# A decoder block: swapped operands of a narrow projection in the mixer, and another order around the transposition bank in attention

**Profile.** The page is one execution under the profiler, slowest core; times in us unless marked ns, Lnnn a source line. Parts: engine busy times, 40 slices in busy tenths (PEclk is TensorE's granted clock), DMA queues, the critical chain, the costliest instruction groups (busy, mean ns, idle before and its releaser), DMA issues. The chain is left out here.

```text
span 3082.6 us, 42614 instructions
## 1 busy us (share of the span) xinstructions
PE 2828.9 (92%) x15456; PEld 2176.4 (71%) x15456; DVE 1590.5 (52%) x2633; ACT 1013.0 (33%) x2345; POOL 567.5 (18%) x532
## 2 busy tenths in 40 slices
PE   7999999999997999999999588988898886999998
PEld 5777777777765777877787466666666655777765
DVE  6787687787674222222221476766776672221122
ACT  6244334333314222212221354444444433222221
POOL 0542453353250100000000011111111110000000
PEclk9999999999998999999999799998999898999999
DMA  3101101101005100111101310111011005112111
GB/s 122 47 10 41 41 0 41 41 0 41 28 7 173 55 29 26 54 54 54 54 0 41 127 42 17 45 48 54 20 41 48 34 28 165 45 41 82 41 41 41
DMA packets 85274, 148.02 MB, mean 48 GB/s; under 512 B 3824, under 2 KB 17776, under 8 KB 85200
## 3 DMA queue, kind: packets, MB, share of 16 engines
q1 hardware_dynamic: 85200, 147.03, 13.7%
HBM read 113.46 MB, written 33.55 MB: 48 GB/s over the span
## 5 line engine op out<-in xcount | busy, mean ns | idle before, releaser
L1202 ACT ACTIVATE at_pr<-at_sc,at_nm 128x256 f32<-128x256 f32 x512 | 236.1, 479 | 251.6 <-DVE at_nm L1349 233.3
L72 PE MATMUL gm_ps<-gm_u_hi,gm_gu_hi 128*128 128x512 f32 (+1 forms) x704 | 279.2, 397 | 4.2 <-DVE gm_gu_lo L157 4.2
L948 DVE TENSOR_TENSOR gm_m_lo<-gm_m,gm_m_hi 128x512 fp32r<-128x512 f32 (+1 forms) x88 | 60.9, 692 | 425.8 <-ACT gm_m_hi L875 425.8
L73 PE MATMUL gm_ps<-gm_u_lo,gm_gu_hi 128*128 128x512 f32 (+1 forms) x704 | 280.2, 398 | 0.0
L74 PE MATMUL gm_ps<-gm_u_hi,gm_gu_lo 128*128 128x512 f32 (+1 forms) x704 | 278.2, 395 | 0.0
L1515 PE MATMUL at_pt<-at_cols,at_pr 128*128 128x128 f32 x1024 | 167.0, 287 | 119.1 <-DVE at_pT L1355 114.4
L72 PE MATMUL mx_ps<-mx_u_hi,mx_win_hi 128*128 128x512 f32 x576 | 240.0, 417 | 7.1 <-DVE mx_xdt L478 6.2
L1515 PEld LDWEIGHTS at_pt<-at_cols,at_pr 128*128 128x128 f32 x1024 | 120.7, 144 | 177.7 <-DVE at_pT L1355 107.0
L73 PE MATMUL mx_ps<-mx_u_lo,mx_win_hi 128*128 128x512 f32 x576 | 235.0, 408 | 0.0
L74 PE MATMUL mx_ps<-mx_u_hi,mx_win_lo 128*128 128x512 f32 x576 | 233.5, 405 | 0.0
L1355 DVE COPY at_pT<-at_pt 128x512 f32<-128x512 f32 x256 | 175.5, 686 | 105.3 <-PE at_pt L1515 101.7
(11 more groups left out here) (264 smaller groups left out, 6262.8 us busy)
## 6 DMA issues: line engine op xcount, KB each, us to landing
mx_xf<-in_x SPq DMA_DIRECT2D x8, 1024.0 KB, 7.5
mx_xr<-in_x SPq DMA_DIRECT2D x8, 1024.0 KB, 5.9
h_scratch<-mx_xr SPq DMA_DIRECT2D x8, 1024.0 KB, 5.0
gm_hf<-h_scratch SPq DMA_DIRECT2D x8, 1024.0 KB, 8.1
gm_xr<-in_x SPq DMA_DIRECT2D x8, 1024.0 KB, 7.2
gm_r<-h_scratch SPq DMA_DIRECT2D x8, 1024.0 KB, 6.1
x_scratch<-gm_r SPq DMA_DIRECT2D x8, 1024.0 KB, 5.1
at_xf<-x_scratch SPq DMA_DIRECT2D x8, 1024.0 KB, 7.3
```

What stands on the lines that cost most here:

```text
L72: nc.tensor.matmul(out, l_hi, r_hi, start=first, stop=False)
L73: nc.tensor.matmul(out, l_hi, r_lo, start=False, stop=False)
L948: V.tensor_tensor(m_lo[j % 2][0:n, :], m[j % 2][0:n, :], m_hi[j % 2][0:n, :].bitcast(F32), ALU.subtract).then_inc(s["ml"], 1)
L1202: A(pr[h][:, t, :], SC[h][:, SEQ * t:SEQ * t + SEQ], ACT.Exp, bias=nm[:, 4 * n + h, t:t + 1], accum_out=sums[:, 2 * b + t, 4 * g + h:4 * g ...
```

**Old kernel.**

| what | value |
| --- | --- |
| time, median of 3 (lowest to highest) | 3084.33 us (3083.51 to 3084.49) |
| the profiled execution: time, span | 3084.36 us, 3082.6 us |
| busy TensorE / VectorE / ScalarE / GpSimd | 2828.9 / 1590.5 / 1013.0 / 567.5 us |
| mean granted TensorE clock | 0.954 |
| mixer, 141 to 920 us: TensorE busy, granted clock | 769.69 us, 0.96 |
| attention, 1760 to 2540 us: TensorE busy, granted clock | 655.83 us, 0.93 |
| attention, 1760 to 2540 us: VectorE / ScalarE / GpSimd busy | 543.59 / 343.81 / 121.89 us |
| TensorE's transposes of probabilities wait for VectorE's copy | 114.4 us, 55 times, longest 7.3 us |

**Reference program.**

```python
x = layernorm(x + mixer_and_mlp(x))          # stages "mx" and "gm"
x = layernorm(x + cross_attention(x, ctx))   # stage "at"
x = layernorm(x + quantised_mlp(x))          # stage "qm"

# in the mixer (16 heads of 64, state 128):
zxbcdt = rmsnorm(x) @ in_proj_w.T            # z 1024 | x, B, C 1280 | dt 16 columns
xBC = silu(causal_conv4(xBC) + conv_b)
dt = softplus(dt + dt_bias)
dA = exp(dt * -exp(A_log))
h = h * dA + dt * B * x;  y = h . C          # per step

# in attention (16 heads of 32):
p = softmax(q @ k.T / sqrt(32));  out = (p @ v) @ Wo.T + bo
```

**Modification.** In the mixer the dt projection takes the 16 weight columns as stationary operand and the 512 tokens as moving one; ScalarE copies the 16 x 512 result to SBUF, and four transposes bring it back to tokens on partitions, into the same bank, behind the first convolution projection. The selector and the transposed decays get 128 rows instead of 32, the others zero. In attention VectorE empties PT after head 2 ahead of the second `take` of a step; the statistics are dealt over steps 3 and 4 as one and three, ahead of `invert`; the copy of the transposed inverse sums (`take_rT`) goes from VectorE to ScalarE; ScalarE splits the context one place earlier; and GpSimd makes two of the four low parts of the context after `residual_rstd` instead of before it.

```diff
 # mixer
-        sel = sb("sel", [2 * NH, NH], F32R)
+        sel = sb("sel", [P, NH], F32R)
-        daT = sb("daT", [2 * NH, NT], F32R)
+        daT = sb("daT", [P, NT], F32R)
...
 # mixer, ScalarE, main
+                act.wait_ge(s["dtp"], i + 1)
+                at(act, s["acc"], 7 * i)
+                A(sq[0:NH, :], MISC[0:NH, :], ACT.Copy).then_inc(s["dtc"], 1)
+                tap(i, 0)
                 act.wait_ge(s["nab"], i + 1)
                 A(d["ee"], d["nab"], ACT.Exp).then_inc(s["ee"], 1)
-                tap(i, 0)
...
 # mixer, VectorE: two memsets to zero (sel, daT) at the start, and
-                dve.wait_ge(s["dtp"], i + 1)
+                dve.wait_ge(s["dtt"], i + 1)
...
 # mixer, TensorE
-                T.matmul(BC[h % 2][:, :], sel[:, h:h + 1].to_broadcast([2 * NH, P]), daT[:, :], start=True, stop=True).then_inc(s["bc"], 1)
+                T.matmul(BC[h % 2][:, :], sel[:, h:h + 1].to_broadcast([P, P]), daT[:, :], start=True, stop=True).then_inc(s["bc"], 1)
...
-                for t in range(TT):
-                    for k in range(KD):
-                        last = mm3(nc, MISC[:, NH * t:NH * t + NH], u_hi[:, k, P * t:P * t + P], u_lo[:, k, P * t:P * t + P],
-                                   win_hi[:, k, E_DT:DIP], win_lo[:, k, E_DT:DIP], k == 0, k == KD - 1)
+                for k in range(KD):
+                    last = mm3(nc, MISC[0:NH, :], win_hi[:, k, E_DT:DIP], win_lo[:, k, E_DT:DIP],
+                               u_hi[:, k, :], u_lo[:, k, :], k == 0, k == KD - 1)
                 last.then_inc(s["dtp"], 1)
-                for n in range(4):
+                conv_in(i, 0, (s["dtc"], i + 1))
+                for t in range(TT):
+                    last = T.transpose(MISC[:, NH * t:NH * t + NH], sq[0:NH, P * t:P * t + P], ident[0:NH, 0:NH])
+                last.then_inc(s["dtt"], 1)
+                for n in range(1, 4):
                     conv_in(i, n)
...
 # attention, ScalarE, main (take_rT is new here, as it was on VectorE)
                     exp(i, n, 0)
+
+                    if n == 0 and not step_0(i):
+                        take_rT(i - 1, HG - 1)
+                    elif n % 2 == 0 and n > 0:
+                        take_rT(i, n // 2 - 1)
                     exp(i, n, 1)
...
+                    if more and n in CTX:
+                        split_c(i + 1, CTX[n][0])
                     exp(i, n, 3)
                     if more and n in TURN:
                         split_u(i + 1, TURN[n][1])
                     if more and n in CTX:
-                        split_c(i + 1, CTX[n][0])
+                        split_c(i + 1, CTX[n][1])
...
-                    if more and n in CTX:
-                        split_c(i + 1, CTX[n][1])
 # attention, GpSimd, main
                 if more:
-                    for k in range(KD):
-                        context_low(i + 1, k)
+                    context_low(i + 1, 0)
+                    context_low(i + 1, 1)
                 out_low(i, 0)
                 if not step_0(i):
                     residual_rstd(nc, pool, s, i - 1, mv, var, rstd, eps, mhalf)
+                if more:
+                    context_low(i + 1, 2)
+                    context_low(i + 1, 3)
                 out_low(i, 1)
 # attention, VectorE, main
                     row_max(i, n, 3)
-                    if n == 0 and not step_0(i):
-                        take_rT(i - 1, HG - 1)
-                    elif n % 2 == 0 and n > 0:
-                        take_rT(i, n // 2 - 1)
-                    elif more and n in TURN:
+                    if more and n in TURN:
                         split_u(i + 1, TURN[n][0])
...
-                    if n % 2 == 1:
-                        invert(i, n // 2)
-                    if has(i, 2 * n + 1, more):
-                        take(i, 2 * n + 1)
                     if not step_0(i):
                         if n == 3:
-                            for t in range(3):
+                            statistics(i - 1, 0, before(i, 5) + 1)
+                        elif n == 4:
+                            for t in range(1, 4):
                                 statistics(i - 1, t, before(i, 5 + t) + 1)
-                        elif n == 4:
-                            statistics(i - 1, 3, before(i, 8) + 1)
                             gather(i - 1)
                         elif n == 5:
                             normed(i - 1)
+                    if n % 2 == 1:
+                        invert(i, n // 2)
                     take_pT(i, n, 2)
+                    if has(i, 2 * n + 1, more):
+                        take(i, 2 * n + 1)
```

More of the change, by code:

```diff
@@ L190, in stage_mixer @@
     with ExitStack() as ctx:
-        dve_0 = su.stage(smalls=2, dves=6)
+        dve_0 = su.stage(smalls=2, dves=8)
         def sb(name, shape, dt=F32):
@@ L245, in stage_mixer @@
                      lambda n: n % KI if n < IN_PIECES else KI + n % TT)
-        names = ("xf xr st sq r0 r un T uhi ulo dtp in G dat bc zp xt y out ss a nab ee u ln c rec c2 sp dt dta da dah dal "
+        names = ("xf xr st sq r0 r un T uhi ulo dtp dtc dtt in G dat bc zp xt y out ss a nab ee u ln c rec c2 sp dt dta da dah dal "
                  "dac tap cv sl Ge z xd sc M t g gs glo acc sse rg h1").split()
@@ L311, in first @@
                 act.wait_ge(su.small, su.smalls)
-                act.wait_ge(su.dve, dve_0 + 4)
+                act.wait_ge(su.dve, dve_0 + 6)
                 A(a_neg[:, :, :], a_log, ACT.Exp).then_inc(su.act, 1)
@@ L439, in first @@
                 V.memset(ones[:, :], 1.0).then_inc(su.dve, 1)
+                V.memset(sel[:, :].bitcast(F32), 0.0).then_inc(su.dve, 1)
+                V.memset(daT[:, :].bitcast(F32), 0.0).then_inc(su.dve, 1)
                 dve.wait_ge(su.small, su.smalls)
                 V.tensor_scalar(a_log, a_log, 85.0, None, ALU.min).then_inc(su.dve, 1)
-                V.tensor_copy(sel[:, :], sel_f[:, :]).then_inc(su.dve, 1)
+                dve.wait_ge(su.dve, dve_0 + 5)
+                V.tensor_copy(sel[0:2 * NH, :], sel_f[:, :]).then_inc(su.dve, 1)
                 wt.low(dve, KD)
@@ L512, in main @@
                 if step_0(i):
-                    dve.wait_ge(su.dve, dve_0 + 6)
+                    dve.wait_ge(su.dve, dve_0 + 8)
                 V.tensor_tensor(d["dta"], d["dt"], a_neg[:, :, :], ALU.mult).then_inc(s["dta"], 1)
@@ L525, in main @@
                 at(dve, s["bc"], NH * i)
-                V.tensor_copy(daT[:, :], Y[0:2 * NH, :]).then_inc(s["dac"], 1)
+                V.tensor_copy(daT[0:2 * NH, :], Y[0:2 * NH, :]).then_inc(s["dac"], 1)
                 dve.wait_ge(s["dac"], 3 * i + 1)
                 for b in range(2):
-                    V.memset(daT[:, SEQ * b:SEQ * b + 1].bitcast(F32), 0.0).then_inc(s["dac"], 1)
+                    V.memset(daT[0:2 * NH, SEQ * b:SEQ * b + 1].bitcast(F32), 0.0).then_inc(s["dac"], 1)
                 for n in range(4, NCONV - 1):
@@ L593, in first, with project @@
                     turn(i, k)
-            def project(bank, e):
+            def project(bank, e, also=None):
                 for k in range(KD):
+                    if also is not None and k == KD - 1:
+                        pe.wait_ge(*also)
                     last = mm3(nc, bank[:, :], win_hi[:, k, e:e + P], win_lo[:, k, e:e + P],
@@ L599, in project, with conv_in @@
                 return last
-            def conv_in(i, n):
+            def conv_in(i, n, also=None):
                 if step_0(i) and n % 4 == 2:
@@ L607, in conv_in @@
                     at(pe, s["h1"], TT * i)
-                project(CB[n], E_X + P * CH[n]).then_inc(s["in"], 1)
+                project(CB[n], E_X + P * CH[n], also).then_inc(s["in"], 1)
             def z_in(i, c):
@@ L629, in spread @@
                     if step_0(i):
-                        pe.wait_ge(su.dve, dve_0 + 5)
+                        pe.wait_ge(su.dve, dve_0 + 7)
                     pe.wait_ge(s["dac"], 3 * i + 3)
@@ L667, in main @@
                 at(pe, s["xd"], KI * i)
-                for t in range(TT):
-                    for k in range(KD):
-                        last = mm3(nc, MISC[:, NH * t:NH * t + NH], u_hi[:, k, P * t:P * t + P], u_lo[:, k, P * t:P * t + P],
-                                   win_hi[:, k, E_DT:DIP], win_lo[:, k, E_DT:DIP], k == 0, k == KD - 1)
-                last.then_inc(s["dtp"], 1)
-                for n in range(4):
+                for k in range(KD):
+                    last = mm3(nc, MISC[0:NH, :], win_hi[:, k, E_DT:DIP], win_lo[:, k, E_DT:DIP],
+                               u_hi[:, k, :], u_lo[:, k, :], k == 0, k == KD - 1)
+                last.then_inc(s["dtp"], 1)
+                conv_in(i, 0, (s["dtc"], i + 1))
+                for t in range(TT):
+                    last = T.transpose(MISC[:, NH * t:NH * t + NH], sq[0:NH, P * t:P * t + P], ident[0:NH, 0:NH])
+                last.then_inc(s["dtt"], 1)
+                for n in range(1, 4):
                     conv_in(i, n)
```

(11 more changed lines are left out.)

**Forecast.** The prediction took TensorE to set the pace in both changed stages, mixer and attention. From 3084 us it subtracted 39 us (mixer) and 57 us (attention), giving 2988 us, range 2950 to 3030 us.

**Outcome.** Run time went down by 4.4%.

| what | before | after |
| --- | --- | --- |
| time, median of 4 (lowest to highest) | 3083.93 us (3083.51 to 3084.49) | 2946.94 us (2944.89 to 2947.87) |
| ratio, 95% interval | | 0.9557 (0.9542 to 0.9572) |
| span of the profiled execution | 3082.6 us | 2943.1 us |
| mean granted TensorE clock | 0.954 | 0.973 |
| TensorE's transposes of probabilities wait for VectorE's copy | 114.4 us | 48.4 us |

The kernel is 137 us faster, against a forecast of 96 us. In the trace, the last reduction of the mixer begins at 860.67 us instead of 917.37 us, 57 us sooner, and the first scores of attention to the last take 689.7 us instead of 770.9 us, 81 us less; the two other stages keep their lengths within 2 us.

A forecast was written before the change was run, and what follows sets the result against it.

The forecast's parts named there:

- The dt projection, 5.3 us a tile, 39 us: Mixer: swapping the operands turns 48 matmuls (7.2 us) into 12 (2.8 us) plus four transposes; about 39 us in all.
- The feared case: dt matmuls stay at the lower clock (gain 10 us), later projection-bank release stalls 56 steps (42 us): 3116 us; slower 0.03.
- The padding to 128 rows costs two memsets, once: Mixer: padding to 128 rows was counted only as two memsets, done once, with no gain.
- The longest wait, 7.25 us: Attention: with statistics moved behind rstd and the bank's copy ahead of the q remainder, about 5 us go.
- The 4.05 us wait: Attention: this TensorE wait for VectorE's copy out of the transposition bank loses about 2.5 us a tile.
- a little: Attention: some of the low clock after the long waits is regained, within 9 us a tile; no size of its own.
- The two reasons given: For the 4.05 us wait: two of three statistics move on, and the copy passes a residual; about 2.5 us.
- its three waits: Attention, per tile: 7.25 us wait loses about 5 us, 4.05 us wait about 2.5; the next step saves 0.5.
- Other waits will grow: Attention: growth of other waits was the reason to take 57 us instead of 63 us.
- seven full tiles: Attention: the gain of 9 us a tile was counted for seven tiles, 63 us.
- ScalarE has room for the copies of the inverse sums: Attention: ScalarE was said to have room for these copies of 0.7 us.

**Why the prediction had the sign right and the size too small.**

The forecast was 2988 us, made of 39 us in the mixer and 57 us in attention; measured were 2946.94 us, 57.0 us in the mixer and 80.0 us in attention. The main cause of the gain is that TensorE, which sets the pace, stands still less in attention, because VectorE empties the transposition bank sooner: with the end of VectorE's step alone put back into the old order (the emptying of a projection bank and three of the statistics ahead of the copy) the kernel took 2996.65 us, 49.7 us more (36.8 us in one of its four runs, in which the granted clock stayed higher). Of the 41 us by which the forecast fell short, 16.6 us are a term that it put at nothing (the padding to 128 rows), 1.4 us are the dt projection, and 23.0 us are attention, where a full tile lost 12.65 us instead of 9 us.

- **The dt projection, 5.3 us a tile, 39 us: right.** The twelve wide matmuls take 2.77 us instead of 7.2 us, and the clock behind them is 1.00 instead of 0.52. The swap was not taken back by itself: the rest of the mixer's gain, 57.0 less the 16.6 us of the next point, is 40.4 us. With the padding taken back and the swap kept, each of the last seven tiles takes 34.2 us from the last reduction of the tile before to its first spread, where it was 39.2 or 40.8 us. The feared case, that 16 weight columns leave the clock low, didn't come.
- **"The padding to 128 rows costs two memsets, once": this step failed.** Padding the spread's operands from 32 to 128 rows was read as bookkeeping and is worth 16.6 us: with the two operands alone cut back to 32 rows the kernel took 2963.56 us. Around a pair of matmuls of 32 rows, between matmuls of 128 rows, TensorE lost 0.38 us in one turn of the head loop (8.49 against 8.11 us), and it was in the trace of before: 0.59 us from the start of four transposes to the start of the spread, which is now 0.41 us. The Trainium skill, TensorEngine Tiling (Array Packing), section Key Properties, says that a change of the tiling mode drains TensorE. The trace agrees for a change of rows. For a change of the weight columns it differs from place to place: 0.23 us from start to start from 16 to 128 columns (762.34 to 762.57), the same as between two matmuls of one shape, but 0.33 us where matmuls with 64 columns follow one with 128 (324.33 to 324.66, both in the kernel after).
- **The longest wait, 7.25 us, would lose about 5 us: nearly right, by a mechanism that was only half seen.** It lost 4.5 us. The 3.59 us that VectorE's normalisation waited for GpSimd's rstd were put down to GpSimd's order. With this order alone put back, that wait was 3.34 us and the kernel took 2959.76 us, 12.8 us more. But with the end of VectorE's step and GpSimd's order both old the kernel took 3009.64 us and the wait was 0.60 us; it came back in full only when ScalarE split the context at its old place too, at 3026.98 us. When ScalarE splits early, rstd is ready 2.3 us behind the first score matmul of the step even in GpSimd's old order, when it splits late 4.7 us; and VectorE asks for it 1.0 us ahead of that matmul with the new end of its step, 1.7 us behind it with the old one. So ScalarE's split cures most of the wait as long as VectorE is late, and GpSimd's new order is needed because VectorE has become early. The forecast had no term for ScalarE's split.
- **The 4.05 us wait would lose about 2.5 us, and the clock give "a little": too small.** The wait lost 3.3 us. The two reasons given are worth 2.4 us (1.78 us with the statistics put back, 0.62 us with the take put back); the other 0.90 us came from ScalarE's earlier split, which the forecast had no term for. And the busy time of its stretch fell from 12.31 to 10.50 us, since behind a wait of 0.75 us the clock stayed at 1.00, where it had been 0.79 to 0.89. All of a tile gained 2.2 us of busy time; the forecast had about 1 us (9 us a tile less the 5, 2.5 and 0.5 us of its three waits), and this term was legible in the granted clock of the two stretches with the long waits (0.89 and 0.82 in one tile).
- **The three waits of 0.8 to 1.3 us a tile were left out.** Together they lost 2.0 us. The copy out of the transposition bank, made ahead of the emptying of a projection bank (the take), shortens the wait in six stretches of a tile and not in the two long ones only: with the take alone put ahead again the kernel took 2968.52 us, 21.6 us more, 0.5 to 0.8 us in each of six stretches.
- **"Other waits will grow", attention's 63 us cut to 57 us: wrong for the six tiles in the middle.** There none of TensorE's waits for the copy grew, and in all they went from 114.4 to 48.4 us. In two stretches they did grow, from 0.44 to 1.31 us in the first tile and from 1.42 to 3.50 us in the last. The forecast counted seven full tiles; six gave 12.65 us, and the first and the last 3.6 and 1.7 us.
- **ScalarE has room for the copies of the inverse sums: right.** With only these copies left of the change in attention a tile took 102.16 us, against 102.14 us before. What the split one place earlier is worth when GpSimd's order is the new one wasn't tried.

**What to carry to other kernels.**

Where one engine sets the pace and another empties its only buffer, price every copy out of that buffer in every step, and put the copy ahead of all work that nobody waits for; a short wait that recurs in six steps of eight (0.5 to 0.8 us each here) can be worth as much as one long one. A row count that changes between two neighbouring matmuls is a cost of its own, to be looked for in the distance between their starts, not in their durations. When a wait is cut, read also the granted clock of the stretch behind it: of the 4.56 us a tile that dealing out the statistics gave in the profiled execution, 1.70 us was waiting and the rest busy time.

**What the runs showed of the hardware that was not expected.**

A pair of matmuls with 32 rows between matmuls with 128 rows cost 0.38 us more than the same pair with 128 rows of which 96 are zero, at the same granted clock of 1.00. Matmuls of 32 rows are not slow among their like: attention's score matmuls, in groups of four with 32 rows and 256 columns, start 0.12 us apart (2195.84 to 2195.96 in the kernel before). The step from 128 rows to 32 shows there too, though no run changed it: four transposes are followed by the first of these after 0.53 us (2195.09 to 2195.62) and by a matmul of 128 rows after 0.35 us (2208.78 to 2209.13). Attention keeps this step in the kernel after.

A conversion of 128x16 on VectorE that mostly takes 0.18 us took 0.99 us where it ran beside GpSimd's low part of the context, in the kernel before:

```profile
2195.09 2.50 POOL L1272 TENSOR_TENSOR at_c_lo<-at_cf,at_c_hi 128x512 fp32r<-128x512 f32 x2 [20.88 <-ACT at_c_hi L1183]
...
2195.41 0.99 DVE L1362 CAST at_r_hl<-at_rinv 128x16 fp32r<-128x16 f32 x1
2196.44 1.18 DVE L1364 TENSOR_TENSOR at_r_hl<-at_rinv,at_r_hl 128x16 fp32r<-128x16 f32 x1
```

In the kernel after one of GpSimd's two parts is made 4 us earlier (2089.61 and 2093.66 in its tile 4), and the same two took 0.40 and 0.18 us there, ahead of the copy that TensorE waits for. Two kernels that differ only in ScalarE's split show it by itself. With VectorE's and GpSimd's old order and the split late, GpSimd makes the two parts back to back, and the second of VectorE's pair lasts until they end (2137.41 and 2137.37):

```profile
2134.87 2.50 POOL L1295 TENSOR_TENSOR at_c_lo<-at_cf,at_c_hi 128x512 fp32r<-128x512 f32 x2 [20.88 <-ACT at_c_hi L1195]
2136.22 1.19 DVE L1387 TENSOR_TENSOR at_r_hl<-at_rinv,at_r_hl 128x16 fp32r<-128x16 f32 x1
```

With the split early, only one part is made here, and the same operation, behind its end, takes 0.18 us:

```profile
2122.84 1.28 POOL L1295 TENSOR_TENSOR at_c_lo<-at_cf,at_c_hi 128x512 fp32r<-128x512 f32 x1 [3.11 <-ACT at_c_hi L1195]
2124.18 0.18 DVE L1387 TENSOR_TENSOR at_r_hl<-at_rinv,at_r_hl 128x16 fp32r<-128x16 f32 x1
```

TensorE's wait behind it is 3.15 us instead of 4.05 us. The Trainium skill, SBUF — State Buffer, section SBUF: two separate sides, describes a pair of ports that a GpSimd operation shares with VectorE operations of some kinds, those with two SBUF inputs among them; whichever starts first holds it for the whole instruction. The rows of the operation with two inputs agree with that.
